# Attention outputs of the small chunks: VectorE scales and adds them from PSUM in one operation

### What is the reference?

```python
def attention(xn, W_K, W_Q, W_V, W_O):           # 16 heads of 128, 2048 positions, model size 256
    k = einsum('ihd,bpd->biph', W_K, xn)          # q and v alike
    scores = einsum('biph,biqh->biqp', k, q)
    masked = scores * mask - 1e10 * (1 - mask)    # causal
    attn = softmax(masked / sqrt(128), axis=-1)
    z = einsum('biqp,biph->biqh', attn, v)
    return einsum('df,bqf->bqd', W_O, z_flat)     # the sum over heads is a running sum in this kernel

xn = layernorm(x)
ffn = fwht(silu(xn @ W1.T) * (xn @ W3.T)) @ W2.T
return x + attention(xn, ...) + ffn
```

### What does the change do?

For the small chunks, ScalarE's two scaled copies into `share` and GpSimd's addition (128x512) are gone; VectorE does two `scalar_tensor_tensor` operations of 128x256, which read PSUM, multiply by the row factor and add `acc`. They stand between the transposes of the long and of the short row in steps 0, 2, 4 and 6. The big chunks stay with ScalarE and GpSimd. The semaphore `out_added` becomes two, one for either kind, and the counts of `shared` and `out_added` go by half the chunks; TensorE's wait for a free PSUM bank after a small chunk is for VectorE's semaphore.

```diff
--- before.py
+++ after.py
@@ -210,7 +210,7 @@
         pt_hi_done, pt_lo_done = sem("pt_hi_done"), sem("pt_lo_done")
         z_product, z_hi_done, z_lo_done = sem("z_product"), sem("z_hi_done"), sem("z_lo_done")
         wo_product, rcp_done, summed = sem("wo_product"), sem("rcp_done"), sem("summed")
-        shared, out_added = sem("shared"), sem("out_added")
+        shared, out_added = sem("shared"), [sem("big_added"), sem("small_added")]
 
         G_FREE = 2
 
@@ -233,6 +233,10 @@
         def piece_count(h, s, n):
 
             return 3 * (STEPS * h + s) + n + 1
+
+        def half_count(h, z):
+
+            return CHUNKS // 2 * h + z // 2 + 1
 
         def step_before(h, s, back):
             return (h, s - back) if s >= back else (h - 1, s - back + STEPS)
@@ -317,7 +321,7 @@
             bring(HEADS - 1, STEPS - 1, 1)
             for z in range(CHUNKS):
                 c = Z_ORDER[z]
-                sp.wait_ge(out_added, z_count(HEADS - 1, z))
+                sp.wait_ge(out_added[z % 2], half_count(HEADS - 1, z))
                 sp.dma_start(out_v[c], acc[:, 2 * c:2 * c + 2, :]).then_inc(out_stored, 16)
             sp.wait_ge(out_stored, 16 * CHUNKS)
 
@@ -365,9 +369,9 @@
 
             def add(h, z):
                 c = Z_ORDER[z]
-                pool.wait_ge(shared, z_count(h, z))
-                pool.tensor_tensor(acc[:, 2 * c:2 * c + 2, :], share[:, z % 2, :, :],
-                                   acc[:, 2 * c:2 * c + 2, :], ALU.add).then_inc(out_added, 1)
+                pool.wait_ge(shared, half_count(h, z))
+                pool.tensor_tensor(acc[:, 2 * c:2 * c + 2, :], share[:, z // 2 % 2, :, :],
+                                   acc[:, 2 * c:2 * c + 2, :], ALU.add).then_inc(out_added[0], 1)
 
             def p_to_lo(h, s, n):
 
@@ -405,10 +409,6 @@
                     if not (first and s < 2) and not (over and s >= 2):
                         for n in range(3):
                             p_to_lo(hh, ss, n)
-                    if s in O_SMALL:
-                        back, z = O_SMALL[s]
-                        if not (first and back) and not (over and not back):
-                            add(h + back, z)
 
             pool.wait_ge(wv_loaded, 16)
             for k in range(KD):
@@ -563,11 +563,11 @@
             def output(h, z):
                 c = Z_ORDER[z]
                 act.wait_ge(rcp_done, z_count(h, z))
-                wait(act, out_added, z_count(h, z) - 2)
+                wait(act, out_added[0], half_count(h, z) - 2)
                 act.wait_ge(wo_product, z_count(h, z))
                 for t in range(2):
                     j = 2 * c + t
-                    ins = act.activation(share[:, z % 2, t, :], ring_bank(("O", z))[:, t * D:(t + 1) * D], ACT.Copy,
+                    ins = act.activation(share[:, z // 2 % 2, t, :], ring_bank(("O", z))[:, t * D:(t + 1) * D], ACT.Copy,
                                          scale=row_rcp[:, j:j + 1])
                 ins.then_inc(shared, 1)
 
@@ -598,8 +598,6 @@
                         z_to_hi(h, O_BIG[s][1])
                     if not over:
                         exponential(h, s, 2)
-                    if s in O_SMALL and not absent(O_SMALL[s][0]):
-                        output(h + O_SMALL[s][0], O_SMALL[s][1])
                     if s < 2 and not over:
                         kq_to_hi(h, ("Q", s + 1))
                     if s == 3 and more and not over:
@@ -773,6 +771,20 @@
                 dve.tensor_tensor(z_lo[:, :], bank(Z, 0, CHUNK_Q), z_hi[:, :].bitcast(F32),
                                   ALU.subtract).then_inc(z_lo_done, 1)
 
+            def output_small(h, z):
+
+                c = Z_ORDER[z]
+                dve.wait_ge(rcp_done, z_count(h, z))
+                dve.wait_ge(wo_product, z_count(h, z))
+
+                wait(dve, out_added[1], half_count(h, z) - 1)
+                for t in range(2):
+                    j = 2 * c + t
+                    ins = dve.scalar_tensor_tensor(
+                        out=acc[:, j, :], in0=ring_bank(("O", z))[:, t * D:(t + 1) * D], scalar=row_rcp[:, j:j + 1],
+                        in1=acc[:, j, :], op0=ALU.mult, op1=ALU.add)
+                ins.then_inc(out_added[1], 1)
+
             def reciprocals(h, m):
 
                 dve.wait_ge(exped, piece_count(h, 2 * m + 1, 2))
@@ -802,6 +814,8 @@
                         transpose_blocks(h, s, 0)
                     if s == 7 and more:
                         kq_to_lo(h, ("K", 1))
+                    if s in O_SMALL and not absent(O_SMALL[s][0]):
+                        output_small(h + O_SMALL[s][0], O_SMALL[s][1])
                     if not over:
                         transpose_blocks(h, s, 1)
                     if s < 2 and not over:
@@ -925,7 +939,7 @@
                         return
                 which, i = ITEMS[n]
                 if which == "O":
-                    pe.wait_ge(shared, z_count(h - back - (1 if i >= 3 else 0), i))
+                    pe.wait_ge(out_added[1] if i % 2 else shared, half_count(h - back - (1 if i >= 3 else 0), i))
                 else:
                     pe.wait_ge(proj_lo, kq_count(h - back, (which, i)))
```

### What does the profiler show before the change?

How to read it: one execution, slowest core, us unless ns; L and a number is a source line. 1 busy time by engine, 2 the same in 40 slices (tenths; PEclk the granted TensorE clock), 3 DMA queues, 4 the chain that set the end, 5 groups by cost and what they waited for, 6 DMA issues and landing times.

```text
span 1450.0 us, 26628 instructions
## 1 busy us (share of the span) xinstructions
PE 1351.6 (93%) x8104; PEld 1195.5 (82%) x8104; DVE 957.7 (66%) x2133; ACT 931.0 (64%) x1879; POOL 996.1 (69%) x660
## 2 busy tenths in 40 slices
PE   3989999969999999999999999999999999999985
PEld 2778888758888888888888888888888888888875
DVE  7743300277777777777777777777777767777760
ACT  3312244457777777777777777777777777777772
POOL 4420000066979797979797979797979787979785
PEclk8999999989999999999999999999999999999998
DMA  4100056579898989898988898888888888888884
GB/s 147 69 1 0 0 145 186 169 228 286 248 281 259 288 256 286 270 286 253 285 263 280 259 289 268 284 259 280 255 281 270 265 275 266 284 269 288 248 266 153
DMA packets 278459, 335.14 MB, mean 231 GB/s; under 512 B 62736, under 2 KB 251280, under 8 KB 273808
## 3 DMA queue, kind: packets, MB, share of 16 engines
q1 hardware_dynamic: 278416, 334.65, 73.6%
HBM read 173.08 MB, written 161.48 MB: 231 GB/s over the span
## 4 chain that ended last, share of the span: by engine, by line
PE 36%; POOL 23%; issue 20%; DVE 7%; ACT 5%; DMA 4%; SPq 3%; POOLq 0%; DVEq 0%; ACTq 0%
POOL pt_lo L378 15%; PE ps L827 12%; PE ps L828 12%; PE ps L829 12%; POOL acc L369 5%; SPq L276 3%; DMA scratch<-raw 3%; ACT raw L546 2%; DVE had L759 2%; DVE raw L769 2%; POOL v_lo L383 1%; DVE k_lo L672 1%; ACT pt_hi L555 1%; DMA raw<-w3t 1%; DMA pt_lo<-scratch 1%
## 5 line engine op out<-in xcount | busy, mean ns | idle before, releaser
L378 POOL TENSOR_TENSOR pt_lo<-pt_lo,pt_hi 128x640 fp32r<-128x640 f32 (+11 forms) x384 | 661.8, 1753 | 161.2 <-ACT pt_hi L555 161.1
L546 ACT ACTIVATE raw<-ps,had 128x1024 f32<-128x1024 f32 (+7 forms) x384 | 329.5, 867 | 226.0 <-DVE had L762 206.5
L769 DVE STREAM_TRANSPOSE raw<-raw 128x2048 f32<-128x2048 f32 (+15 forms) x256 | 322.0, 1292 | 99.5 <-ACT raw L546 97.2
L827 PE MATMUL ps<-pt_hi,v_hi 128*128 128x256 f32 (+1 forms) x1152 | 326.8, 284 | 29.7 <-POOL pt_lo L378 29.2
L828 PE MATMUL ps<-pt_lo,v_hi 128*128 128x256 f32 (+1 forms) x1152 | 331.7, 288 | 0.0
L829 PE MATMUL ps<-pt_hi,v_lo 128*128 128x256 f32 (+1 forms) x1152 | 329.8, 286 | 0.0
L555 ACT CAST pt_hi<-pt_lo 128x640 fp32r<-128x640 f32 (+11 forms) x384 | 283.4, 819 | 15.1 <-DMA pt_lo<-scratch 14.9
L759 DVE TENSOR_REDUCE had<-ps 128x1 f32<-128x1024 f32 (+1 forms) x256 | 238.0, 950 | 64.7 <-PE ps L829 64.5
L827 PEld LDWEIGHTS ps<-pt_hi,v_hi 128*128 128x128 f32 x1152 | 222.2, 193 | 38.6 <-issue 30.1
L827 PE MATMUL ps<-k_hi,q_hi 128*128 128x512 f32 (+3 forms) x640 | 239.0, 373 | 7.4 <-ACT raw L546 7.4
L829 PE MATMUL ps<-k_hi,q_lo 128*128 128x512 f32 (+3 forms) x640 | 234.6, 366 | 0.0
(11 more groups left out here) (102 smaller groups left out, 2218.3 us busy)
## 6 DMA issues: line engine op xcount, KB each, us to landing
all_values<-raw SPq DMA_DIRECT2D x16, 1024.0 KB, 5.0
v_next<-all_values SPq DMA_DIRECT2D x16, 1024.0 KB, 5.4
scratch<-raw SPq DMA_DIRECT2D x64, 256.0 KB, 5.5
pt_lo<-scratch SPq DMA_DIRECT2D x16, 1024.0 KB, 5.4
scratch<-raw SPq DMA_DIRECT2D x64, 240.0 KB, 5.0
pt_lo<-scratch SPq DMA_DIRECT2D x16, 960.0 KB, 6.0
scratch<-raw SPq DMA_DIRECT2D x64, 224.0 KB, 5.2
pt_lo<-scratch SPq DMA_DIRECT2D x16, 896.0 KB, 4.8
```

The source lines that it names most:

```text
L378: pool.tensor_tensor(lo, lo.bitcast(F32), hi.bitcast(F32), ALU.subtract).then_inc(pt_lo_done, 1)
L546: act.activation(to[:, first // P:(first + n) // P], ps[:, a * BANK:a * BANK + n].rearrange("p (i g k) -> p i g k", g=4, k=BLK), ACT.Exp, ...
L769: dve.transpose(v, v).then_inc(blocked, 1)
L827: pe.matmul(dst, a[0], b[0], start=start, stop=False, skip_group_check=True)
```

### How fast was the old version?

| | |
|---|---|
| time, median of 3 runs | 1448.76 us (1448.01 to 1451.03) |
| profiled execution | 1451.85 us, span 1450.0 us |
| TensorE (PE) busy | 1351.6 us, 93% |
| VectorE (DVE) busy | 957.7 us, 66% |
| ScalarE (ACT) busy | 931.0 us, 64% |
| GpSimd (POOL) busy | 996.1 us, 69% |

### Faster or slower?

The kernel now needs 0.61% more time.

The changed kernel takes 1457.58 us (median of 6 runs, 1456.51 to 1458.94), against 1448.47 us for the kernel before on the same chip (6 runs, 1445.97 to 1451.03): ratio 1.0061, 95% interval 1.0048 to 1.0075, so about 9 us slower.

What follows compares the result with a forecast made beforehand. TensorE bounds the head loop, won or lost only through its waits; 15 heads times 0.3 to 0.7 us is +4.5 to +10.5 us, less about 1.5 us at the launch's end: near +5 us, 1454 us, range 1442 to 1465 us.

Steps and rivals of the forecast that it cites:

- the relief: Step 2: without GpSimd's addition ahead of the value split, the split could start perhaps 0.6 us earlier.
- the direction: Whole kernel: slower, near +5 us; chance of slower by over 0.2% was 0.53.
- the mechanism in step 2: In step 2 VectorE's pair delays step 3's maxima and GpSimd's split; TensorE's wait ends 0.3 to 0.7 us later.
- the added wait for z: Step 3: the pair's 0.85 us land on TensorE's wait for z's low part, within the 0.3 to 0.7 us.
- the price: VectorE's two added operations, each priced as the low part of z, 0.42 us: 0.85 us for both.
- Steps 4 and 6: In these steps VectorE has idle time, so nothing changes.
- the sum: 15 heads times 0.3 to 0.7 us, +4.5 to +10.5 us, less about 1.5 us: near +5 us.
- the way to the other side: If step 3's exponentials aren't held up, GpSimd's 0.6 us a head stands: about 1440 us; faster by over 0.2%: chance 0.27.
- the end of the launch: Last chunk: a copy and a 1.29 us addition become one VectorE pair, saving about 1.5 us.

### Why was the prediction right, and where it was not?

**The main cause.** The kernel became 9.1 us slower (1457.58 against 1448.47 us) because VectorE's pair, 0.83 to 0.84 us, was put ahead of the next step's maxima in two places where VectorE had no idle time, steps 0 and 2. The maxima hold up the exponentials, these the high part of v on ScalarE, and that GpSimd's splits, which TensorE waits for in step 4; the relief of ScalarE and GpSimd gives back a part only. The length of an undisturbed head (one without a late transfer from DRAM, as most are in the profiles before and after) follows the moment at which GpSimd starts on the low part of v in step 3, measured from the head's first transpose; in all eight kernels the next head begins 44.31 to 44.36 us later:

| kernel | low part of v starts, us | undisturbed head, us |
|---|---|---|
| before | 26.21 | 70.57 |
| small chunks of steps 4 and 6 on VectorE | 26.20 | 70.56 |
| of steps 0, 4 and 6 | 26.59 | 70.94 |
| of step 2 alone | 26.57 | 70.92 |
| all four (the change) | 26.97 | 71.33 |
| all four, each pair behind both transposes | 26.94 | 71.29 |
| all four, step 2's pair behind step 3's maxima | 26.17 | 70.53 |
| VectorE's four pairs left out, ScalarE and GpSimd relieved | 25.82 | 70.13 |

With step 2's pair behind the maxima the kernel took 1450.65 us, against 1451.04 us of the kernel before, measured alongside it.

**Right: the direction and the mechanism in step 2.** The prediction said that the pair would add its length to the wait for the low part of z in step 3, and that step 3's delayed maxima would hold up ScalarE's high part of v and GpSimd's split. The wait for z went from 0.67 to 1.46 us, and GpSimd, without its addition, stood idle for 1.59 us until the high part of v came. With step 2's pair alone the wait in step 4 ended 0.37 us later, where the prediction had 0.3 to 0.7 us. It also said that the added wait for z would lie within the loss through the maxima: with the pair moved behind the maxima that wait was 1.56 us and the loss was gone.

**Right: the price.** Two operations at the price of the low part of z, 0.85 us; measured 0.83 to 0.84 us. Steps 4 and 6 were said to cost nothing, and cost nothing.

**Wrong: the sum left out step 0.** The prediction named step 2 as the place where it hurts, and steps 4 and 6 as harmless, and said nothing of step 0. But in step 0 VectorE goes from the transposes through the low part of q to step 1's maxima without idle time as well. Timeline of the kernel before:

```profile
855.34 2.50 DVE L769 STREAM_TRANSPOSE raw<-raw 128x2048 f32<-128x2048 f32 x2 [1.55 <-ACT raw L546]
857.77 0.65 DVE L736 SCALAR_TENSOR_TENSOR q_lo<-ps,q_hi 128x512 fp32r<-128x512 f32 x1
858.34 1.81 DVE L759 TENSOR_REDUCE had<-ps 128x1 f32<-128x1024 f32 x2
```

Its pair costs 0.38 us a head, as much as step 2's. The forecast 0.3 to 0.7 us a head for step 2 alone was near its low end (0.35 us measured), and the head's 0.76 us were above it. That is the main reason why the time is 3.6 us above the predicted 1454 us, though inside 1442 to 1465 us. That it is no further off is luck in part: 15 heads times 0.76 us are 11.4 us, over twice the forecast total of about 5 us, and the long heads of the kernel before, which the prediction did not have, took some of it off. The forecast's own bounds, +4.5 to +10.5 us less 1.5 us, have their middle at +6 us, not +5 us.

**Partly wrong: the relief.** Without ScalarE's and GpSimd's work for the small chunks the wait in step 4 was to end about 0.6 us earlier. With VectorE's pairs left out of the changed kernel, an undisturbed head was 0.44 us shorter than before. But the kernel took 1455.34 us against 1451.04 us. In its profile ten of the 15 heads have ScalarE waiting 0.6 to 1.9 us in step 3 for the weights' transfer from DRAM, against two heads before; its longer heads add up to about 13 us more than as many undisturbed ones. A halved TensorE clock in two heads, as many as before, accounts for some 3 us of that; the rest goes mostly with the late transfers. So the way to the other side, about 1440 us, wasn't there even with VectorE's work for nothing.

**Wrong: the end of the launch.** About 1.5 us were to be saved behind the last chunk. From the last head's first transpose to the end were 98.77 us before and 98.57 us after, 0.2 us less. How much of that the last head's own longer waits took back was not separated.

**Not foreseen: long heads.** In the profile before, two of 15 heads took 2.1 to 2.2 us more at a lower granted clock; after, none did. Without these two the profiled spans would lie 10.6 us apart instead of 6.3 us.

### What carries over to other kernels?

Before work goes to an engine because its busy share is low (VectorE 66%), look at each place where it is inserted: ask whether the engine is idle right after it, and who waits for what comes next. Here the same 0.84 us cost nothing in two steps and 0.35 to 0.38 us in two others, and moving it by a few instructions, behind the operations that start the next stage, brought 0.80 us of 71.33 us back. An engine that is relieved gains only as far as its inputs come earlier too; GpSimd lost 1.29 us of work ahead of step 3 and got 1.59 us of idle time.

The Trainium skill, page "Perfetto Trace Analysis", section "Optimization Strategies", says to optimize the engines that block the critical path when the matmul engine waits for others. The case agrees in its numbers: ScalarE's 46.9 us and GpSimd's 79.3 us less were worth 0.44 us of an undisturbed head, and one pair of VectorE's moved within its own queue was worth 0.80 us.

### What did the runs show of the hardware?

A slightly longer wait of TensorE can be followed by half its clock, but need not be. The long head of before at 1137.63 to 1210.25 us: ScalarE's split of the weights in step 3 waits 1.29 us for the transfer from DRAM, where another head has 0.34 us; TensorE then waits 1.75 us in step 4 instead of 1.28 us. Timelines of ScalarE and of TensorE, in both heads:

```profile
1093.09 2.20 ACT L555 CAST pt_hi<-pt_lo 128x960 fp32r<-128x960 f32 x3 [0.34 <-DMA pt_lo<-scratch]
...
1164.62 2.20 ACT L555 CAST pt_hi<-pt_lo 128x960 fp32r<-128x960 f32 x3 [1.29 <-DMA pt_lo<-scratch]
```

```profile
1099.22 0.38 PE L827 MATMUL ps<-pt_hi,v_hi 128*128 128x256 f32 x1 [1.28 <-POOL pt_lo L378]
...
1170.39 0.39 PE L827 MATMUL ps<-pt_hi,v_hi 128*128 128x256 f32 x1 [1.75 <-POOL pt_lo L378]
```

Windows of the same kernel around it (busy time and number of instructions of each engine, then the granted clock, the DMA share and GB/s):

```profile
1169.00:1170.00 1.00, 0.00 (x0) 0.00 (x0) 0.97 (x4) 0.29 (x1) 1.00 (x1) 1.00 0.79 315
1170.00:1171.00 1.00, 0.61 (x3) 0.62 (x4) 0.91 (x8) 1.00 (x3) 1.00 (x3) 0.82 0.98 409
1171.00:1174.00 3.00, 3.00 (x16) 3.00 (x16) 2.38 (x2) 3.00 (x9) 2.72 (x4) 0.50 0.99 337
1174.00:1175.00 1.00, 1.00 (x9) 1.00 (x9) 0.12 (x1) 1.00 (x3) 1.00 (x2) 0.98 0.88 261
```

The granted clock is 0.50 from 1171 to 1174 us, the lower level of 1.2 GHz, though TensorE is busy all the time by then; it follows the wait of 1.75 us, and the head is 2.05 us longer. Counted from each head's first transpose, the wait itself ends 0.59 us later than in the other head, so about 1.5 us go with the lower clock. Waits of 1.28 us in other heads are not followed by it. Such a wait stands also in a head of the kernel with VectorE's four pairs left out, and in one of the kernel with step 2's chunk alone on VectorE:

```profile
959.79 0.38 PE L837 MATMUL ps<-pt_hi,v_hi 128*128 128x256 f32 x1 [1.74 <-POOL pt_lo L383]
```

```profile
888.99 0.38 PE L857 MATMUL ps<-pt_hi,v_hi 128*128 128x256 f32 x1 [1.73 <-POOL pt_lo L392]
```

The windows behind them, in the same order:

```profile
960.00:963.00 3.00, 3.00 (x18) 3.00 (x18) 2.32 (x7) 3.00 (x9) 2.92 (x5) 0.61 0.99 344
```

```profile
890.00:893.00 3.00, 3.00 (x23) 2.83 (x23) 2.50 (x2) 3.00 (x9) 2.71 (x4) 1.00 1.01 344
```

The first head took 72.56 us, 2.43 us more than an undisturbed one of its kernel. The second took 72.06 us, 1.14 us more, and its clock stayed at 1.00. In the profiles of all eight kernels, the first head of each left aside, eleven heads have a wait of 1.67 to 1.75 us in step 4; the granted clock fell to 0.50 behind six of them and stayed at 1.00 behind five. What decides between them, these traces do not show.

In the heads of these two rows ScalarE's split waits 1.22 and 1.37 us for the transfer. In the change, TensorE's longest wait for GpSimd from 450 to 1300 us is 0.9 us, and no head was long. A reading that fits is that VectorE's delay left the transfer more time, an advantage of the slower order, and that a faster order gives its gain back to late transfers; this was read from the traces and not tried by a run of its own.

The Trainium skill, page "TensorE: Matmul & The Clock Gate", section "What's actually happening", says that a gate passes half or all of the 2.4 GHz clock, by how busy TensorE has been of late. The trace agrees with the two levels, 0.50 and 1.00.
